# Two routed steps of a mixture-of-experts kernel: both hidden turns together, both down products behind them

**Trace summary.** The page is one execution under the profiler, slowest core; times in us unless marked ns, Lnnn a source line. Parts: engine busy times, 40 slices in busy tenths (PEclk is TensorE's granted clock), DMA queues, the critical chain, the costliest instruction groups (busy, mean ns, idle before and its releaser), DMA issues.

```text
span 986.0 us, 17866 instructions
## 1 busy us (share of the span) xinstructions
PE 933.2 (95%) x6175; PEld 427.1 (43%) x6176; DVE 706.4 (72%) x1211; ACT 516.5 (52%) x1034; POOL 460.0 (47%) x325
## 2 busy tenths in 40 slices
PE   6999999879999999999999998999999999999998
PEld 3444444323433444444343445665444444444453
DVE  5585766669999999999999994587544444444356
ACT  2442222239999999999999994211222222222211
POOL 2053343306787677677777786202122222222175
PEclk9999999989999999999999999899999999999999
DMA  8952424459888888787878665622686788898265
GB/s 305 249 160 107 139 86 138 119 132 157 146 128 140 135 135 146 139 134 147 145 126 145 108 108 156 240 78 54 194 260 192 232 266 256 270 282 264 77 186 158
DMA packets 293761, 163.67 MB, mean 166 GB/s; under 512 B 271936, under 2 KB 271936, under 8 KB 291264
## 3 DMA queue, kind: packets, MB, share of 16 engines
q1 hardware_dynamic: 252896, 131.61, 55.7%
q0 software_dynamic: 7008, 22.81, 7.0%
q10 hardware_dynamic: 33792, 8.39, 4.9%
HBM read 69.85 MB, written 26.28 MB: 97 GB/s over the span
## 4 chain that ended last, share of the span: by engine, by line
PE 52%; POOL 21%; issue 9%; DVE 8%; ACT 5%; DMA 4%; ACTq 0%; POOLq 0%; SPq 0%; DVEq 0%
POOL arena_a L1707 19%; PE ps L862 15%; PE ps L874 8%; PE ps L637 6%; PE ps L614 6%; PE ps L810 4%; PE ps L654 4%; ACT arena_a L1044 3%; DVE span_max L1290 3%; PE ps L854 2%; DMA q_t<-parts 2%; PE ps L739 2%; PE ps L821 2%; PE ps L696 1%; DMA arena_a<-in_wq 1%
## 5 line engine op out<-in xcount | busy, mean ns | idle before, releaser
L1290 DVE TENSOR_REDUCE span_max<-ps 128x1 f32<-128x481 f32 (+2 forms) x400 | 351.2, 904 | 19.5 <-PE ps L654 11.5
L1044 ACT ACTIVATE arena_a<-ps,exp_bias,q_step 128x962 uint8<-128x962 f32 (+1 forms) x288 | 329.8, 1156 | 23.0 <-DVE exp_bias L1310 12.6
L1707 POOL CAST arena_a<-arena_a 128x3072 bf16<-128x3072 uint8 x100 | 273.7, 2747 | 122.0 <-DMA arena_a<-arena_a 112.7
L654 PE MATMUL ps<-arena_a,q_t 128*128 128x481 bf16 (+1 forms) x864 | 224.0, 373 | 20.3 <-DVE span_max L1290 8.3
L862 PE MATMUL ps<-arena_a,xt 128*64 x480 | 153.5, 463 | 1.8 <-ACT xt L1109 1.0
L864 PE MATMUL ps<-q_t,xt 128*64 128x352 f32 x480 | 153.5, 463 | 0.0
L654 PEld LDWEIGHTS ps<-arena_a,q_t 128*128 128x128 bf16 x864 | 62.0, 98 | 149.8 <-ACT arena_a L1044 70.9
L1099 ACT COPY proj_r<-ps 128x128 f32<-128x128 f32 (+1 forms) x129 | 25.3, 269 | 179.1 <-PE ps L821 165.5
L862 PEld LDWEIGHTS ps<-arena_a,xt 128*64 128x64 f32 x480 | 63.0, 137 | 80.0 <-issue 78.0
L696 PEld LDWEIGHTS ps<-v_q,arena_a 128*128 128x128 bf16 x2400 | 75.9, 96 | 27.9 <-POOL arena_a L1707 9.5
L637 PE MATMUL ps<-arena_a 128*128 128x512 f32 (+1 forms) x192 | 83.0, 578 | 4.5 <-ACT xt L1007 3.6
(11 more groups left out here) (195 smaller groups left out, 1109.9 us busy)
## 6 DMA issues: line engine op xcount, KB each, us to landing
arena_a<-in_w_up SPq DMA_DIRECT2D x19, 1408.0 KB, 6.5
arena_a<-in_w_down SPq DMA_DIRECT2D x19, 768.0 KB, 9.2
key_parts<-parts SPq DMA_DIRECT2D x23, 512.0 KB, 2.7
expert_out<-xt POOLq DMA_DIRECT2D x30, 256.0 KB
arena_a<-in_ctx_t SPq DMA_DIRECT2D x3, 1536.0 KB, 14.1
expert_out<-xt SPq DMA_DIRECT2D x11, 256.0 KB, 2.9
arena_a<-in_wkv SPq DMA_DIRECT2D x2, 1024.0 KB, 12.8
token_rows<-xt SPq DMA_DIRECT2D x7, 256.0 KB, 13.1
```

The lines of the kernel that those rows point to most:

```text
L654: last = mm(ps[:, bank + b, 0:w], q_t[:, head, t * P:(t + 1) * P], k_t[head % NK][:, a:a + w], start=True, stop=True)
L1044: nc.scalar.activation(halves[:, :, a:a + w], ps[:, bank:bank + 2, 0:w], ACT.Exp, bias=exp_bias[:, n % 2:n % 2 + 1], scale=step_of, accum_ ...
L1290: v.tensor_reduce(span_max[:, n % 2, j:j + 1], ps[:, bank:bank + len(blocks), 0:w], AX.XY, ALU.max).then_inc(s_max, 1)
L1707: p.tensor_copy(p_t[n % NPT].rearrange("p c q -> p (c q)").rearrange("p (j i) -> p j i", j=2), pt_u8[n % NT8].rearrange("p (i j) -> p j i" ...
```

**Timings so far.**

| what | value |
| --- | --- |
| median of three runs | 987.2 us |
| profiled execution, its own time | 987.98 us |
| profiled execution, span | 986.0 us |
| mean granted TensorE clock | 0.989 |
| PE busy | 933.2 us (95%) |
| DVE busy | 706.4 us (72%) |
| ACT busy | 516.5 us (52%) |
| POOL busy | 460.0 us (47%) |
| routed steps on PE | from 687.2 to about 925 us |
| DMA share, 780 to 820 us | 0.81 |
| DMA share, 860 to 900 us | 0.87 |

**Reference program.**

```python
# 16 experts, each token takes 4 (2 of 4 groups first); INTER = 352; float32
h = silu(einsum('td,eid->eti', xt, W1)) * einsum('td,eid->eti', xt, W3)
expert_out = einsum('eti,edi->etd', h, W2)
y = einsum('etd,te->td', expert_out, combine)          # combine: the router's weights
z = silu(xt @ Ws1.T) * (xt @ Ws3.T) @ Ws2.T            # the shared experts
x = x + tanh(g_ffn[0]) * (y + z)
```

**Modification.** The loop's pass is laid out anew. TensorE now does first and second up product of the even step, the first of the odd one, the turns of both waiting hidden tiles in PSUM banks 5 and 0, the second up product of the odd step, and both down products. ScalarE and VectorE follow that order, `right_down` has two buffers, and an expert has at least two units.

```diff
-    MIN_UNITS = 1
+    MIN_UNITS = 2
...
-        right_down = v_q32[:, T * D:T * D + DNC]
+        right_down = [[v_q32[:, T * D + c * D:T * D + (c + 1) * D] for c in range(IC)],
+                      [v_q32[:, T * D + (IC + c) * D:T * D + (IC + c + 1) * D] for c in range(IC - 1)]
+                      + [q_f32[:, UPC:UPC + D]]]
+        TURN_BANK = [0, 5]
...
+            def transpose_two(u):
+                pe.wait_ge(s_hm, u + 1)
+                pe.wait_ge(s_ht, u - 1)
+                for q in (1, 0):
+                    for c in range(IC):
+                        last = nc.tensor.transpose(ps[0:IW[c], TURN_BANK[q], c * P:(c + 1) * P],
+                                                   h_mul[:, q, c * P:c * P + IW[c]], ident[:, :])
+                    last.then_inc(s_htr, 1)
...
             def pair(b, first):
...
+                routed_first(s0, 0, c0, need0)
+                c1, need1 = column(s1), needed(s1)
+                routed_second(s0, 0, c0)
+                routed_first(s1, 1, c1, need1)
+                transpose_two(u0)
+                routed_second(s1, 1, c1)
+                if first:
+                    down(u0 - 1, 0, 1)
+                else:
+                    down_halves(u0 - 1, s0 - 1, before, 1)
+                down_halves(u0, s0, c0, 0)
...
-            def routed(s, q):
-                act.wait_ge(s_xec, s + 1)
-                act.wait_ge(s_xr[q], rows_in(s + 2, q))
-                copy_hidden(PRE + s - 1, (PRE + q + 1) % 2)
-                turn_rows(s + 2, q)
-                silu(PRE + s, (PRE + q) % 2)
-                join_halves(s + 1, 1 - q)
+            join_halves(1, 1)
+
+            def pair(b):
+                s0 = b * 2
+                act.wait_ge(s_xec, s0 + 2)
+                act.wait_ge(s_xr[0], rows_in(s0 + 2, 0))
+                silu(PRE + s0, 0)
+                turn_rows(s0 + 2, 0)
+                act.wait_ge(s_xr[1], rows_in(s0 + 3, 1))
+                copy_hidden(PRE + s0 - 1, 1, P, TURN_BANK[1])
+                copy_hidden(PRE + s0, 0, P, TURN_BANK[0])
+                turn_rows(s0 + 3, 1)
+                silu(PRE + s0 + 1, 1)
+                for q in range(2):
+                    join_halves(s0 + 2 + q, q)
...
+            def pair(b, keep_even, keep_odd):
+                s0 = b * 2
+                col0 = right_column(s0)
+                keep_even()
+                copy_down(0, col0)
+                col1, need1 = right_column(s0 + 1), right_needed(s0 + 1)
+                dve.wait_ge(s_first_up, s0 + 1)
+                dve.wait_ge(s_wready, need1)
+                copy_up(0, col1)
+                gate(PRE + s0, 0)
+                dve.wait_ge(s_h, PRE + s0 + 1)
+                copy_up(1, col1)
+                col2, need2 = right_column(s0 + 2), right_needed(s0 + 2)
+                dve.wait_ge(s_first_up, s0 + 2)
+                dve.wait_ge(s_wready, need2)
+                copy_up(0, col2)
+                gate(PRE + s0 + 1, 1)
+                dve.wait_ge(s_h, PRE + s0 + 2)
+                copy_up(1, col2)
+                keep_odd()
+                copy_down(1, col1)
```

More of the change, by code:

```diff
@@ L871, in down_halves @@
                 pe.wait_ge(s_ya, u - 1)
-                pe.wait_ge(s_right_down, s + 1)
+                pe.wait_ge(s_right_down, s * 2 + 2)
                 for c in range(IC):
@@ L876, in down_halves @@
                     last = mm(ps[HR:P, 6 + q, :], h_t[0:IW[c], q, c * P + HR:(c + 1) * P],
-                              right_down[0:IW[c], c * D:(c + 1) * D], start=(c == 0), stop=(c == IC - 1))
+                              right_down[q][c][0:IW[c], :], start=(c == 0), stop=(c == IC - 1))
                 last.then_inc(s_y, 1)
@@ L918, in needed, with routed_first, routed_second @@
                 return pe.value_load(weight_need[0:1, bass.ds(s * 2, 1)], min_val=1, max_val=EX)
-            def routed(s, q, col, need, col_before, look_up):
-                u = PRE + s
+            def transpose_two(u):
[6 more added lines that the diff above has]
+                    last.then_inc(s_htr, 1)
+            def routed_first(s, q, col, need):
                 pe.wait_ge(s_wready, need)
                 pe.wait_ge(s_xec, s + 1)
[L925 to L935, removed]
+                pe.wait_ge(s_hm, PRE + s - 1)
+                up_halves(s, q, col, 0, 1 + 2 * q).then_inc(s_first_up, 1)
+            def routed_second(s, q, col):
+                up_halves(s, q, col, 1, 2 + 2 * q).then_inc(s_h, 1)
             def pair(b, first):
                 s0, s1 = b * 2, b * 2 + 1
+                u0 = PRE + s0
                 before = None if first else column(s0 - 1)
                 c0, need0 = column(s0), needed(s0)
-                c1, need1 = routed(s0, 0, c0, need0, before, lambda: (column(s1), needed(s1)))
-                routed(s1, 1, c1, need1, c0, lambda: None)
+                routed_first(s0, 0, c0, need0)
[9 more added lines that the diff above has]
+                down_halves(u0, s0, c0, 0)
             pe.wait_ge(s_slots, 1)
@@ L1093, in silu, with copy_hidden @@
                                      ).then_inc(s_silu, 1)
-            def copy_hidden(u, q, rows=P):
+            def copy_hidden(u, q, rows=P, bank=5):
                 act.wait_ge(s_htr, u + 1)
                 for c in range(IC):
-                    last = nc.scalar.copy(h_t[0:IW[c], q, c * P:c * P + rows], ps[0:IW[c], 5, c * P:c * P + rows])
+                    last = nc.scalar.copy(h_t[0:IW[c], q, c * P:c * P + rows], ps[0:IW[c], bank, c * P:c * P + rows])
                 last.then_inc(s_ht, 1)
@@ L1134, in _ @@
             with act.Fori(0, pairs) as b:
-                for q in range(2):
-                    routed(b * 2 + q, q)
+                pair(b)
             for u in range(PRE, SU):
@@ L1515, in copy_up, with copy_down @@
                               ).then_inc(s_right_up[w], 1)
[L1517 to L1532, removed]
+            def copy_down(q, col):
+                if q == 0:
+                    v.tensor_copy(v_q32[:, T * D:T * D + DNC], arena_a[:, bass.ds(col + UPC, DNC)]).then_inc(s_right_down, 2)
+                else:
+                    v.tensor_copy(v_q32[:, T * D + DNC:T * D + DNC + (IC - 1) * D],
+                                  arena_a[:, bass.ds(col + UPC, (IC - 1) * D)]).then_inc(s_right_down, 1)
+                    v.tensor_copy(right_down[1][IC - 1], arena_a[:, bass.ds(col + UPC + (IC - 1) * D, D)]
+                                  ).then_inc(s_right_down, 1)
+            def pair(b, keep_even, keep_odd):
[19 more added lines that the diff above has]
+                copy_down(1, col1)
             choose_groups()
@@ L1560, in _ @@
                     weigh_ranks()
-            col1 = routed(0, 0, right_column(0), lambda: keep_shared(PRE - 1, PRE - 1))
-            routed(1, 1, col1, lambda: keep_routed(0, 0, None))
+            pair(0, lambda: None, lambda: keep_shared(PRE - 1, PRE - 1))
             pairs = dve.value_load(n_pairs[0:1, 0:1], min_val=(MINT + 1) // 2, max_val=MAXT // 2)
             before_last = dve.value_load(n_pairs[0:1, 1:2], min_val=(MINT + 1) // 2 - 1, max_val=MAXT // 2 - 1)
[L1566 to L1572, removed]
+            pair(1, lambda: keep_routed(0, 0, None), lambda: keep_routed(1, 1, None))
             with dve.Fori(2, pairs) as b:
-                keep_pair(b, False)
+                pair(b, lambda: keep_routed(b * 2 - 2, 0, (b - 1) * 16), lambda: keep_routed(b * 2 - 1, 1, (b - 1) * 16))
+            keep_routed(pairs * 2 - 2, 0, before_last * 16)
             def add_gathered(n):
```

**Effect.** Run time went up by 3.1%.

The change makes the kernel slower: 1017.89 us median (1016.31 to 1020.79, 4 runs) against 986.9 us for the kernel before (986.27 to 987.58, 4 runs). That is 31.0 us more, a ratio of 1.0312 with a 95% interval of 1.0293 to 1.0331. The profiled execution took 1016.31 us, with a span of 1014.4 us where it was 986.0.

What follows compares the result with a forecast made beforehand. The prediction took TensorE, never waiting at full clock, to bound the routed stage. It summed 987 + 19 for late gathers - 4 for merged turns = 1002 us, and predicted 1001 us, range 982 to 1014, slower at 0.72.

Steps and rivals of the forecast that it cites:

- TensorE bounds the stage and a merged turn saves about 0.25 us a pair, 4 us in all: Routed stage: TensorE never waits; six transposes together lose one entry and exit, saving 0.25 us a pair, 4 us over 15.
- The silu and gate chain hides behind the next first up product: Between a pair's up products and turns: the 1.6 us silu and gate chain fits behind the next first half, 2.4 us.
- The even gather is issued late in the pair and has about 5.3 us: GpSimd issues the even token gather behind the odd step's store, 11.9 us into the pair, leaving about 5.3 us.
- The gather is late by 1.2 to 2.5 us in some 12 of 14 pairs, 12 x 1.6 = 19 us: Even gathers beside weight loads take 6.5 to 7.8 us, and their lateness is not absorbed: about 19 us added.
- The clock is full: TensorE's clock in the routed stage was called full; the sum holds no term for a lower clock.
- A late turn costs what it waits: At the turns after late gathers, the sum counted only the lateness, about 1.6 us in each of 12 pairs.
- Weights of the odd step's expert come too late: Odd step's expert weights are freed later, where VectorE already waited 2.9 us for them; no time in the sum.

**Why the prediction had the right chain of waits and too small a time.**

The main cause of the measured outcome, 1017.9 us instead of 986.9: in the changed order GpSimd issues the gather of the even step's token rows behind a store that now comes late in the pair, and ScalarE wants those rows before the even silu. Behind a weight load the gather takes 6 to 8.6 us where it has 5.5, and the lateness runs through silu and gate to the turn, ahead of which TensorE waited 23.0 us in 13 of the 15 pairs. After the four longest of these waits its clock was lower for a while, which cost some 6 us more.

Three runs show it, each by its ratio to the kernel before. It was 1.0312 for the changed kernel, 1.0025 with the gathers issued ahead of the stores and nothing else altered, 1.0031 with ScalarE's wait for the rows moved behind the even silu, to the copies of the turned hidden rows, and 0.998 with the weight loads cut to 64 KB and both orders kept. It takes all three together: the late issue, the early want and the load in between. The lower clock was seen in the changed kernel's four pairs and not in the pairs without a long wait; no run holds the waits and changes the clock alone.

Point by point, first what the prediction said:

- *TensorE bounds the stage and a merged turn saves about 0.25 us a pair, 4 us in all.* Right: a pair's turns cost 0.95 us instead of 1.26, 4.5 us over 15 pairs.
- *The silu and gate chain hides behind the next first up product.* Right where the rows are in time. With the weight loads cut, no turn waited.
- *The even gather is issued late in the pair and has about 5.3 us.* Right: it had 5.5 us, which is its latency less the turn's wait (8.2 less 2.7, 6.9 less 1.4), and with latencies of at most 4.7 us no turn waited.
- *The gather is late by 1.2 to 2.5 us in some 12 of 14 pairs, 12 x 1.6 = 19 us.* This term was sized too small. The count nearly held (13), but the waits summed to 23.0 us and reached 3.1. The range was built from gathers issued some 3 us behind a load, 6.5 to 7.8 us. Nine of the 13 gathers were much like that and cost 1.3 us each, less than was thought. The other four were issued 0.3 us behind the load, took 8.0 to 8.6 us and cost 2.9 us each.
- *The clock is full.* That was said of the kernel before, and right; the sum then has nothing for the clock after the waits that the prediction itself foresaw. This is the step that failed most, a term put at nothing without a reason. In the four pairs with waits of 2.5 to 3.1 us, TensorE's granted clock fell to a mean of 0.67 to 0.70 over the 5.2 us from the turn on (the levels are 1.2 and 2.4 GHz), and the work up to the odd silu took 4.9 to 5.2 us instead of 3.5: 6.2 us in all. The other pairs, with shorter waits, kept the full clock.
- *A late turn costs what it waits.* It costs about 0.15 us more, half of it ahead of the turn and half before the next up product has its usual pace: 2.0 us for 13 turns.
- *Weights of the odd step's expert come too late.* This was given no time in the sum and cost none. VectorE's 2.9 us of waits for them disappeared. They were back, at 1.6 to 2.4 us, in the three runs whose stage was fast again, and no wait of TensorE followed from them.
- Smaller things it did not have: VectorE copies the second step's weights between the even step's products and the odd one's, and TensorE waited for that once, 1.8 us, in the first pair. Joined rows came late once within the stage, 1.0 us, where the kernel before had one idle moment of 0.8 us.

The sum by measured terms: 23.0 for the turns' waits, 2.0 for what they cost beside, 2.0 more than before for the other waits, 6.2 for the clock, less 4.5 for the merged turns. That is 28.7 us, and the stage grew by 28.7. The shares of a few tenths lean on ends of matmuls that are modelled, so the agreement is closer than it deserves to be. The lateness alone would not have broken the forecast: 987 + 23 - 4.5 is 1005.5 us, within the range of 982 to 1014. What the sum had at nothing, the clock's 6.2 us and the two smaller terms of 2.0, brought it above the upper end, and the median of the four runs lies another 1.6 us above the profiled one. That the result was slower was forecast at 0.72.

How two queues slow one another: the gather's latency is 3.3 to 4.7 us with the weight loads cut and 3.2 to 8.6 us with them. The Trainium skill, "DMA: Bandwidth & Descriptors", section "Queues, rings and completion order", says that each DMA engine takes turns between the queues with work, packet by packet. The trace agrees in so far as neither transfer waits for the other to end. A gather issued at 774.95 us, between the two parts of a weight load (774.63 and 775.00), took 8.6 us, and the load's second part, of 768 KB, 10.3 us: the gather lands first, yet 4 us later than alone. That the engines alternate packet by packet no run here shows.

**What to carry to other kernels.**

When two steps are merged on the bounding engine, follow each buffer's supply through the in-order engines that were left alone: a transfer that stands behind a store moves with that store, and the place where its wait stands on the consumer decides whether the lateness costs anything. Price a gather by the latency it has beside the transfers that the same event releases, since the change can move both onto one instant: 0.3 us behind the load it took 8.0 to 8.6 us here, 2.9 us behind it 6.1 to 7.1. And where the forecast has TensorE idle again and again for some us, add what it loses after each wait, not only the wait: here 1.5 us after each wait of 2.5 to 3.1 us.

**What the hardware showed that was not expected.**

TensorE, stopped for 2.5 to 3.1 us ahead of six transposes, had a lower granted clock afterwards (0.67 to 0.70 as a mean over the next 5.2 us), and lost another 1.5 us each time. With stops of up to 1.8 us it did not. With the even silu put ahead of ScalarE's wait, a stop of 3.8 us ahead of an up product was followed by the lower clock too. The Trainium skill, "TensorE: Matmul & The Clock Gate", section "HAM oscillation — how this bites in real kernels", describes this for a loop that waits for a DMA in each turn and starts the next turn at the lower clock. The trace agrees in kind, in four pairs of 15: about 6 us of loss on top of 23.0 us of waits.

A DMA transpose of 256 KB, 3.1 us at the median in the changed kernel, took 9 to 10 us where weight loads followed one another at 10 us. It took 9.6 us there with the gathers issued ahead of the stores and 10.2 us with the silu put ahead of the wait, and these two kernels lost 2.9 and 7.0 us in that one place. In the kernel before, transposes issued shortly behind a weight load took 7.1 to 9.9 us as well. The link is argued from where the transposes and the loads stand; no run changed the spacing of the loads alone.
